# Zeros of the padded keys on two engines, later ones, and the fixed rows in two transfers: a two-layer kernel on Trainium2

## The chip, the cores and the metric

One Trainium2 chip, all 8 cores. Each core works on one of 8 sequences, with the same program and the same weights, and no core needs another. The metric is the device time in microseconds of the slowest core.

## The reference, cut to what matters

```python
x = L0_attn_x                                  # 8 x 512 x 128, float32
xn = _layernorm(x)
s = _L0_attn_ref(xn, Wq, Wk, Wv, Wo)           # 16 heads of 8, rotary positions, causal softmax
g = _silu(_L0_ffn_ref(xn, gate_w, expert_w))   # xn + the product with one of 8 experts (argmax of the gate)
x = x + s * g
xn = _layernorm(x)
s = _L1_attn_ref(xn, Wq, bq, Wk, bk, Wv, bv, Wo, bo, slopes)   # all keys, + slope * (key - query)
g = _silu(_L1_ffn_ref(xn, Wg, W1, W2))         # relu MLPs of width 256, the best 2 of 8 experts, weighted
x = x + s * g
```

## The kernel before

A core holds its sequence of 512 tokens in four blocks of 128, in two halves (`HALVES`). The 16 heads are taken in four groups of four (`GROUPS`, `MEMBERS`). Scores need full precision, so q and k are each split into a high and a low part; a product with a 0/1 matrix (`sel`, L770 and L771) lays the parts of a group's four heads out in 4 x 32 rows. For the keys this layout is padded: `k_heads` has, for each group and member, a block of 128 rows by 512 keys in which only the member's own 32 rows are filled and all others are zero, so that one product over 128 rows gives one head's scores. The zeros are written once, at the start, by ScalarE: eight steps `("zero", 0, g, i)`, each a cast of 128 x 1024 zeros from `warm_in` (L951). Four of each member's 32 rows hold fixed values, -1 for the rows that meet the query's maximum and the key's position for the slope (`fixed`): they are loaded into four rows of `x_mid` by a transfer on ScalarE's queue (L891, after half 1 of x on L890), cast to `fixed_r` by ScalarE (L895), and then copied into `k_heads` by four transfers on SyncE, one for each member and all groups (L682 to L686), once all zeros are written. The other key rows get there in one of two ways: for some groups ScalarE writes them itself (`placed_at_once`, L945), for the others it writes `k_rows` (L937) and SyncE moves them (`kz`, L698).

`v_ext` holds v for each head beside columns of ones that yield the softmax's sum. There is one for each layer; the ones of layer 0 are set by GpSimd (L1239), those of layer 1 by ScalarE (`("ones", 1)`, L954).

At the start SyncE issues half 0 of x and then the packs of weights in the order of `PACKS` (L674): qk, rope (the cos and sin table), rows, gatev, second (with the causal mask), expert0. The path of the data is: layer norm (`ln`, `xn`, L1083 to L1097) on VectorE and GpSimd, the transpose `xnT` (TensorE L731, copied by ScalarE L900), the projections (L741), the product with cos and sin on VectorE (L1115), the sum (L1122), the high part on ScalarE (L909), the low part on VectorE (L1128), `sel`, then the scores `s` (TensorE L787, causal mask and row maximum on VectorE L1171), `mx` on GpSimd (L1254), `mT`, the scores again, transposed (`st`, L803), exp on ScalarE (L974), the product with v (`pv`, L821), the copy `oc` (L983). Beside attention runs the feed-forward part: gate, the choice of experts, `ohT`, then the expert's 0/1 or weight row goes to HBM (L704) and back to all partitions (`bc`, L709), GpSimd multiplies xnT by it (`xe`, L1271), and TensorE does the product (`y0`, L863; in layer 1 `h` L877 and `y1` L886). "Filler" products of `warm_in` (`warm`, L734) are placed where the plan leaves TensorE idle.

The order of every engine's work is made by a list scheduler on the host while the kernel is built (`work`, `list_schedule`). Each step has an engine, a nominal duration, needs and a rank; nominal landing times of the loads stand in `LOADED`, ScalarE's first free moment for zeros in `ACT_FROM`, the time of a transfer in the `QUEUE` entries. At each point an engine takes, of the steps that could start within its `SLACK` of the soonest, the one with the lowest rank; a rank is the number from `RANK` less `path` times the length of what depends on the step. TensorE's results go to seven banks of PSUM, and `MOST` says how many banks a kind of result may hold at once: S the scores, T the transposed scores, O the accumulators of `pv`, Y those of the experts, W the rest. The engines then run their lists strictly in order, with semaphores for what the steps need, whatever the real times are. Filler is put in where the nominal gap is longer than `WARM_GAP`. The lines of the zero, fixed and ones steps in the scheduler:

```python
for i in range(2):
    add(("zero", 0, g, i), RANK["zero"] + 2 * g + i, [ACT_FROM], (ACT_E, 1.03))
add(("fixed", 0), RANK["fixed"], [(("zero", 0, g, i), ACT_E) for g in range(GROUPS) for i in range(2)], (SP, 0.7 * MEMBERS), (QUEUE, 2.3))
add(("ones", l), RANK["ones"][l], [], (POOL, 1.85) if l == 0 else (ACT_E, 1.85))
```

The first scores wait for the fixed rows (L777), each placed key for its group's zeros (L940), the moved keys for their groups' zeros (L692).

Of the kernel before, what the change touches and what calls it, by code (L numbers as in the profile page):

```python
# [5 lines left out]
F32 = mybir.dt.float32  # L6
# [7 lines left out]
P = 128  # L14
# [15 lines left out]
TERM_ROW, MAX_ROW, SLOPE_ROW = 0, 24, 26  # L30
FIXED_ROWS = 4
TERMS = (("hi", "hi"), ("hi", "lo"), ("lo", "hi"))

# [37 lines left out]
def placed_at_once(l, n, g, t):  # L71

    return n == "k" and ((t == 0 and g < 2) if l == 0 else (g, t) == (0, 1))


# [34 lines left out]
def place(t, kb):  # L110
# [11 lines left out]
          "expert0": 14.0, "w1": 45.0, "w2": 50.0}  # L122
ACT_FROM = 2.7
XE_FROM = 0.475
XE_EVERY = 0.718
GATE_OPS = (5, 16)
SHARE_OP = 12
WARM_GAP = 0.291
WARM_COLUMNS = 384
WARM_FROM, WARM_PRODUCT, COLD_PRODUCT = 1.2, 0.163, 0.3  # L130
SLACK = {PE: 0.012, ACT_E: 0.0, DVE: 0.0, POOL: 0.166, SP: 0.0}
STICK = 0.0
RANK = {
# [5 lines left out]
    "hid": 44.48, "slopes": -6.56, "gating": (-125.05, 112.6), "tail": (108.26, 265.01),  # L139
    "reader": (-75.76, 110.09), "piece": 20.91, "kz": (49.89, 134.55), "fixed": -118.35, "path": 55.89,  # L140
    "near": 28.26, "near_each": 7.71, "later": -41.95, "zero": 74.04, "ones": (-208.5, 180.2),
}


def work():
# [11 lines left out]
    for g in range(GROUPS):  # L157
        for i in range(2):
            add(("zero", 0, g, i), RANK["zero"] + 2 * g + i, [ACT_FROM], (ACT_E, 1.03))
    add(("fixed", 0), RANK["fixed"], [(("zero", 0, g, i), ACT_E) for g in range(GROUPS) for i in range(2)], (SP, 0.7 * MEMBERS), (QUEUE, 2.3))  # L160
    for l in LAYERS:
        add(("ones", l), RANK["ones"][l], [], (POOL, 1.85) if l == 0 else (ACT_E, 1.85))
        b, soon = RANK["layer"] * l, RANK["reader"][l]
# [23 lines left out]
        for t in PIECES[l]:  # L187
# [44 lines left out]
        for t in HALVES:  # L232
            piece = RANK["piece"] * t if l else RANK["later"] * t
            for g in range(GROUPS):
                for n in "qk":
                    r = b + (piece + RANK["chain"][l] + 2 if g == 0 else MEMBERS * g + RANK["sel"][l] + (0 if l else piece))
                    reader, split = sel_reader(n, g), placed_at_once(l, n, g, t)
                    each = (0.33 if reader == DVE else 0.26 if (l, n) == (1, "q") else 0.16) + 0.214
                    add(("sel", l, n, g, t), r, [(("lo", l, n, t), DVE), "rows"] + ([(("slopes", 1), DVE)] if (l, n) == (1, "q") else []),
                        (PE, 0.215),  # L240
                        (reader, MEMBERS * each + OVERLAP[reader] if split else each), reader=r + soon)
                    needs = todo[("sel", l, n, g, t), reader][1]
                    if split:
                        needs += [(("st", 0, g, 1, i, m), PE) for i in range(len(T_PARTS[0][1])) for m in range(MEMBERS)] if l else \
                                 [(("zero", 0, g, i), ACT_E) for i in range(2)]
# [6 lines left out]
                   [(("zero", 0, g, i), ACT_E) for g in moved for i in range(2)]  # L252
            add(("kz", l, t), b + piece + RANK["kz"][l], [(("sel", l, "k", g, t), ACT_E) for g in moved] + read,
                (SP, 0.7 * MEMBERS), (QUEUE, 2.3))
# [8 lines left out]
        for n, (t, g) in enumerate(sequence):  # L263
            pieces = key_pieces(l, t)
            rows = [(("fixed", 0), QUEUE), (("sel", l, "q", g, t), sel_reader("q", g))] + [(("sel", l, "k", g, piece), ACT_E) if placed_at_once(l, "k", g, piece) else (("kz", l, piece), QUEUE)
                                                               for piece in pieces]
# [70 lines left out]
BANKS = 7  # L337
MOST = {"S": 2, "T": 3, "W": 4, "O": 4, "Y": 2}

# [218 lines left out]
def two_layer_kernel(nc, x, packs, fixed, rows_dram, out):  # L558
    ctx = ExitStack()
    with ctx:  # L560
# [56 lines left out]
        def sig(engine, name, *kinds, per=1):  # L617
# [9 lines left out]
        fixed_loaded, fixed_cast = (ctx.enter_context(nc.semaphore(n)) for n in ("fixed_loaded", "fixed_cast"))  # L627
        fixed_in = ctx.enter_context(nc.semaphore("fixed_in"))
        out_stored = ctx.enter_context(nc.semaphore("out_stored"))
# [9 lines left out]
                     if not spread_near(l, t, e)}  # L639
        heads_zeroed = sig(ACT_E, "heads_zeroed", ("zero",))  # L640
        ones_set = [sig(engine, f"ones_set{l}", ("ones", l)) for l, engine in zip(LAYERS, (POOL, ACT_E))]
# [28 lines left out]
        def _(sp):  # L670
# [4 lines left out]
            for step in ORDER[SP]:  # L675
# [4 lines left out]
                if kind == "fixed":  # L680
                    sp.wait_ge(fixed_cast, 1)
                    sp.wait_ge(*heads_zeroed.at(last_of(ACT_E, [("zero", 0, g, i) for g in range(GROUPS) for i in range(2)])))  # L682
                    for m in range(MEMBERS):
                        rows = slice(ROWS * m + MAX_ROW, ROWS * m + MAX_ROW + FIXED_ROWS)
                        sp.dma_start(k_heads[rows, :, m, :].bitcast(F32), fixed_r[:].bitcast(F32).unsqueeze(1).to_broadcast([FIXED_ROWS, GROUPS, SEQ]))\
                          .then_inc(fixed_in, 16)  # L686
                elif kind == "kz":
# [3 lines left out]
                    if l == 0:  # L691
                        sp.wait_ge(*heads_zeroed.at(last_of(ACT_E, [("zero", 0, g, i) for g in moved for i in range(2)])))  # L692
                    else:
# [23 lines left out]
        def _(pe):  # L717
            pe.wait_ge(warm_set, 1)
            for step in ORDER[PE]:
# [168 lines left out]
        @block.scalar  # L888
        def _(act):
            act.dma_start(x_in[:, blocks_of(1)], x[:, blocks_of(1)]).then_inc(x_loaded[1], 16)  # L890
            act.dma_start(fixed_s, fixed).then_inc(fixed_loaded, 16)  # L891
            act.wait_ge(ident_step, 2)
# [3 lines left out]
            for step in ORDER[ACT_E]:  # L896
# [26 lines left out]
                elif kind == "sel":  # L923
# [9 lines left out]
                    else:  # L933
# [4 lines left out]
                        else:  # L938
                            if l == 0:
                                act.wait_ge(*heads_zeroed.at(last_of(ACT_E, [("zero", 0, g, i) for i in range(2)])))  # L940
                            else:
                                act.wait_ge(*W.filled(last_of(PE, [("st", 0, g, 1, i, m) for i in range(len(T_PARTS[0][1])) for m in range(MEMBERS)])))
# [4 lines left out]
                elif kind == "zero":  # L947
                    g, i = step[2:]
                    if step == steps_of(ACT_E, ("zero",))[0]:
                        act.wait_ge(warm_set, 1)  # L950
                    nc.scalar.copy(k_heads[:, g, 2 * i:2 * i + 2, :], warm_in[:].unsqueeze(1).to_broadcast([P, 2, SEQ])).then_inc(heads_zeroed.sem, 1)  # L951
                elif kind == "ones":
# [278 lines left out]
        def _(pool):  # L1231
# [117 lines left out]
```

## Time and profile before

| | us |
|---|---|
| median of 3 runs | 175.98 (174.75 to 176.6) |
| the profiled execution's own time | 174.83 |
| its spans, from a core's first to its last instruction | 169.4 to 172.9 |
| slowest core (1) | 172.9, TensorE's mean granted clock 0.980 |
| core 2 | 169.4, clock 0.990 |

All rows are of the slowest core, 1, unless a core is named. Times count from the core's first instruction. PE is TensorE, DVE VectorE, ACT ScalarE, POOL GpSimd, SP SyncE; PEld is TensorE's loading of weights, and a name with q is the engine's queue of issues. A clock of 1.00 is 2.4 GHz, 0.50 is 1.2 GHz.

### The profile page before, as it was taken

The numbers are of one execution on the slowest core, as the hardware profiler recorded it, in microseconds if no ns is written. First come the engines' busy times: TensorE is split into PE (matmuls) and PEld (weight loads), VectorE is DVE, ScalarE is ACT, GpSimd is POOL, SyncE is SP. The second block draws the span as 40 slices with busy tenths as digits, with TensorE's granted clock in tenths as the row PEclk, the third lists the DMA queues.
The fourth block names the chain that finished last, engine by engine and source line by source line (L and its number), as shares of the span: only waits on it lengthen the run. The fifth ranks groups of instructions, "written<-read, shape, count | busy, mean of one in ns | idle before, by whom it ended". The sixth has DMA issues, their size and how long they took to land.

```text
span 172.9 us, 4012 instructions; the slowest of 8 cores (169.4 to 172.9 us)
## 1 busy us (share of the span) xinstructions
PE 161.7 (94%) x1245; PEld 123.2 (71%) x1245; DVE 115.9 (67%) x359; ACT 107.4 (62%) x240; POOL 42.7 (25%) x83
## 2 busy tenths in 40 slices
PE   7739999988999999999999999999999999999992
PEld 3438677755667687776985887788968977887741
DVE  6417769883678999385538888699937874962041
ACT  4996786430417676786547439598457935893740
POOL 5300001649780332320141003910000000400020
PEclk9996999996999999999999999999999999999999
DMA  5960212999910000001330326000000000001000
GB/s 154 217 224 10 25 40 44 158 206 317 285 74 6 0 4 0 0 4 22 71 123 4 70 33 210 6 0 0 4 0 6 0 0 4 0 0 33 1 0 30
DMA packets 6202, 10.30 MB, mean 60 GB/s; under 512 B 748, under 2 KB 4188, under 8 KB 5928
## 3 DMA queue, kind: packets, MB, share of 16 engines
q1 hardware_dynamic: 6032, 9.93, 22.9%
q8 instruction: 11, 0.18, 0.4%
q10 hardware_dynamic: 152, 0.14, 0.2%
q14 instruction: 7, 0.06, 0.1%
HBM read 8.36 MB, written 0.29 MB: 50 GB/s over the span
## 4 chain that ended last, share of the span: by engine, by line
PE 81%; DVE 7%; ACT 6%; DMA 2%; issue 2%; POOL 1%; ACTq 0%; DVEq 0%
PE bank L803 15%; PE bank L787 14%; PE bank L821 14%; PE bank L877 8%; PE bank L886 8%; PE bank L863 5%; PE bank L741 4%; ACT k_heads L951 3%; PE bank L830 2%; DVE bank L1171 2%; PE bank L795 2%; PE bank L751 2%; PE warm_ps L734 2%; DMA x_mid<-in_fixed 2%; PE bank L847 1%
## 5 line engine op out<-in xcount | busy, mean ns | idle before, releaser
L974 ACT ACTIVATE probs<-bank 128x512 f32<-128x512 f32 (+1 forms) x112 | 55.9, 573 | 15.9 <-PE bank L803 12.2
L787 PE MATMUL bank<-k_heads,q_rows 128*128 128x512 f32 (+3 forms) x128 | 50.9, 437 | 0.0
L1174 DVE TENSOR_REDUCE row_max<-bank 128x1 f32<-128x512 f32 x64 | 42.1, 687 | 10.8 <-PE bank L787 10.4
L803 PE MATMUL bank<-q_maxed,k_heads 128*128 128x256 f32 x224 | 39.6, 287 | 0.0
L803 PEld LDWEIGHTS bank<-q_maxed,k_heads 128*128 128x128 f32 x224 | 35.5, 190 | 5.2 <-issue 1.5
L1171 DVE CUSTOM_DVE_ANT_0 bank<-bank,in_second_s 128x256 f32<-128x256 f32 (+1 forms) x64 | 29.9, 516 | 5.4 <-PE bank L787 5.3
L787 PEld LDWEIGHTS bank<-k_heads,q_rows 128*128 128x128 f32 x128 | 22.7, 192 | 5.4 <-issue 3.4
L821 PE MATMUL bank<-probs,v_ext 128*32 128x256 f32 (+1 forms) x448 | 25.6, 367 | 0.0
L1001 ACT ACTIVATE hid<-bank 128x256 f32<-128x256 f32 x32 | 12.4, 388 | 17.3 <-PE bank L877 16.7
L1254 POOL CAST max_part<-row_max 128x8 fp32r<-128x8 f32 x16 | 3.2, 198 | 78.4 <-DVE row_max L1174 46.5
L1271 POOL TENSOR_TENSOR spread<-xnT,spread 128x256 f32<-128x256 f32 (+1 forms) x20 | 18.5, 947 | 10.2 <-DMA spread<-expert_rows 7.7
L821 PEld LDWEIGHTS bank<-probs,v_ext 128*32 128x32 f32 x448 | 13.6, 109 | 9.3 <-issue 1.9
L886 PE MATMUL bank<-hid,in_w_s 128*128 128x256 f32 x64 | 18.8, 385 | 0.0
L877 PE MATMUL bank<-spread,in_w_s 128*128 128x256 f32 x64 | 18.1, 380 | 0.0
L734 PE MATMUL warm_ps<-warm_in 128*128 128x384 bf16 x61 | 15.4, 375 | 1.2 <-DVE warm_in L1018 1.2
L983 ACT COPY o_sb<-bank 128x256 f32<-128x256 f32 x16 | 6.0, 378 | 16.9 <-PE bank L821 16.9
L1263 POOL TENSOR_SCALAR_AFFINE_SELECT probs<-probs 128x512 f32<-128x512 f32 x16 | 10.0, 647 | 9.1 <-ACT probs L974 9.1
L877 PEld LDWEIGHTS bank<-spread,in_w_s 128*128 128x128 f32 x64 | 11.1, 190 | 1.1
L886 PEld LDWEIGHTS bank<-hid,in_w_s 128*128 128x128 f32 x64 | 10.6, 189 | 1.4 <-ACT hid L1001 0.5
L863 PE MATMUL bank<-spread,in_expert_s 128*128 128x512 f32 x16 | 9.4, 675 | 1.6 <-POOL spread L1271 1.6
L734 PEld LDWEIGHTS warm_ps<-warm_in 128*128 128x128 bf16 x61 | 6.1, 110 | 5.8 <-issue 2.6
L1179 DVE TENSOR_TENSOR q_maxed<-bank,q_rows 128x256 fp32r<-128x256 f32 x16 | 6.7, 418 | 5.2 <-PE bank L795 5.1
(123 smaller groups left out, 184.5 us busy)
## 6 DMA issues: line engine op xcount, KB each, us to landing
spread<-expert_rows SPq DMA_DIRECT2D x8, 256.0 KB, 7.8
in_w_s<-in_w SPq DMA_DIRECT2D x2, 1024.0 KB, 13.3
spread<-expert_rows SPq DMA_DIRECT2D x12, 128.0 KB, 5.4
k_heads<-k_rows SPq DMA_DIRECT2D x8, 96.0 KB
in_second_s<-in_second SPq DMA_DIRECT2D x1, 645.5 KB, 9.7
in_rope_s<-in_rope SPq DMA_DIRECT2D x1, 512.0 KB, 7.5
in_expert_s<-in_expert SPq DMA_DIRECT2D x1, 512.0 KB, 10.5
k_heads<-k_rows SPq DMA_DIRECT2D x4, 72.0 KB
```

Of the source, the lines that this page charges most:

```text
L734: pe.matmul(warm_ps[:, 0:WARM_COLUMNS], warm_in[:, 0:P], warm_in[:, 0:WARM_COLUMNS], start=True, stop=True)
L787: mm = pe.matmul(bank[:, c:c + n], q_rows[:, g, P * qb:P * qb + P], k_heads[:, g, m, 0:n], start=True, stop=True)
L803: mm = pe.matmul(bank[:, c:c + queries(t, q0)], k_heads[:, g, m, P * kb:P * kb + P], q_maxed[:, g, q0:HCOLS * (t + 1)], start=True, stop=True)
L821: mm = pe.matmul(bank[ROWS * m:ROWS * m + ROWS, HCOLS - n:HCOLS], v_ext[l][:, kb, MEMBERS * g + m, :], probs_of(l, g, t)[:, i, m, c:c + n] ...
L863: pe.matmul(bank[:], col["expert0"][:, D * e:D * e + D], spread[e][:], start=e == 0, stop=e == E - 1)\
L877: pe.matmul(bank[:, 0:HCOLS], col["w1"][:, c], spread[e][:, cols_of(t)], start=True, stop=True).then_inc(full, 1)
L886: pe.matmul(bank[:, 0:HCOLS], col["w2"][:, c], hid_of(t, e, f)[:], start=first, stop=last).then_inc(y1_step.sem, 1)
L974: nc.scalar.activation(probs_of(l, g, t)[:, i, m, 0:n], W.bank(step)[:, 0:n], ACT.Exp, scale=1.0 / SQRT_DK)\
L1001: nc.scalar.activation(hid_of(t, e, f)[:], W.bank(step)[:, 0:HCOLS], ACT.Relu).then_inc(W.free_sem(step), 1)
L1171: ins = dve.tensor_tensor_reduce(out=scores, in0=scores, in1=col["causal"][:, SEQ - n:SEQ], scale=1.0, scalar=LOWEST, op0=ALU.add, op1=ALU ...
L1174: ins = dve.tensor_reduce(most, scores, AX.X, ALU.max)
L1271: nc.gpsimd.tensor_tensor(spread[e][:, c], xnT[l][:, c], spread[e][:, c], ALU.mult).then_inc(xe_done.sem, 1)
```

## The change

- The zeros of groups 0 and 1 stay on ScalarE (four steps of 128 x 1024). Those of groups 2 and 3 become one memset each of 128 x 2048 on GpSimd, free to start once GpSimd has done the layer norm of the second half.
- The ones of layer 1 need, in the plan, that the keys of group 1, half 0 are placed; what the engine itself waits for is as before.
- The fixed rows go in two parts of four transfers each: part 0 for group 0, part 1 for groups 1 to 3, each after its own groups' zeros. The scores of a group in layer 0 wait for their part only. 
- On ScalarE's queue the load of the fixed rows is issued ahead of half 1 of x.
- In the plan: `ACT_FROM` 2.7 becomes 4.0, the transfer of the experts' rows 5.2 becomes 7.6 in layer 0 and 5.3 in layer 1, the issue of a fixed transfer 0.7 becomes 0.75, `WARM_GAP` 0.291 becomes 0.232; other slacks (ScalarE 0.097, all others 0); `MOST` has O 3 for 4 and Y 3 for 2; and all ranks are other numbers.

```diff
+FIXED_FOR = ((0,), (1, 2, 3))
...
+def zero_steps(g):
+    return [(ACT_E, ("zero", 0, g, i)) for i in range(2)] if g < 2 else [(POOL, ("zero", 0, g, None))]
+def fixed_with(g):
+    return next(n for n, groups in enumerate(FIXED_FOR) if g in groups)
...
-ACT_FROM = 2.7
+ACT_FROM = 4.0
...
-WARM_GAP = 0.291
+WARM_GAP = 0.232
...
-SLACK = {PE: 0.012, ACT_E: 0.0, DVE: 0.0, POOL: 0.166, SP: 0.0}
+SLACK = {PE: 0.0, ACT_E: 0.097, DVE: 0.0, POOL: 0.0, SP: 0.0}
...
-    "piece": 20.91, "kz": (49.89, 134.55), "fixed": -118.35, "path": 55.89,
+    "piece": 73.09, "kz": (66.55, 119.68), "fixed": -184.77, "path": 50.22, "near": -38.16, "near_each": 24.75,
...
-        for i in range(2):
-            add(("zero", 0, g, i), RANK["zero"] + 2 * g + i, [ACT_FROM], (ACT_E, 1.03))
-    add(("fixed", 0), RANK["fixed"], [(("zero", 0, g, i), ACT_E) for g in range(GROUPS) for i in range(2)], (SP, 0.7 * MEMBERS), (QUEUE, 2.3))
+        for engine, step in zero_steps(g):
+            add(step, RANK["zero"] + 2 * g + (step[3] or 0), [ACT_FROM] if engine == ACT_E else [(("ln", 0, 1), POOL)],
+                (engine, 1.03 if engine == ACT_E else 1.85))
+    for n, groups in enumerate(FIXED_FOR):
+        add(("fixed", 0, n), RANK["fixed"] + n, [(step, engine) for g in groups for engine, step in zero_steps(g)], (SP, 0.75 * MEMBERS), (QUEUE, 2.3))
...
-        add(("ones", l), RANK["ones"][l], [], (POOL, 1.85) if l == 0 else (ACT_E, 1.85))
+        add(("ones", l), RANK["ones"][l], [(("sel", 0, "k", 1, 0), ACT_E)] if l else [], (POOL, 1.85) if l == 0 else (ACT_E, 1.85))
...
-                    (SP, 2.9 if e == (NEAR if spread_near(l, t, 0) else 0) else 0.47), (QUEUE, 5.2))
+                    (SP, 2.9 if e == (NEAR if spread_near(l, t, 0) else 0) else 0.47), (QUEUE, (7.6, 5.3)[l]))
...
-MOST = {"S": 2, "T": 3, "W": 4, "O": 4, "Y": 2}
+MOST = {"S": 2, "T": 3, "W": 4, "O": 3, "Y": 3}
...
                 if kind == "fixed":
                     sp.wait_ge(fixed_cast, 1)
-                    sp.wait_ge(*heads_zeroed.at(last_of(ACT_E, [("zero", 0, g, i) for g in range(GROUPS) for i in range(2)])))
+                    groups = FIXED_FOR[step[2]]
+                    for g in groups:
+                        engine = zero_steps(g)[0][0]
+                        sp.wait_ge(*heads_zeroed[engine].at(last_of(engine, [s for _, s in zero_steps(g)])))
                     for m in range(MEMBERS):
                         rows = slice(ROWS * m + MAX_ROW, ROWS * m + MAX_ROW + FIXED_ROWS)
-                        sp.dma_start(k_heads[rows, :, m, :].bitcast(F32), fixed_r[:].bitcast(F32).unsqueeze(1).to_broadcast([FIXED_ROWS, GROUPS, SEQ]))\
-                          .then_inc(fixed_in, 16)
+                        sp.dma_start(k_heads[rows, groups[0]:groups[-1] + 1, m, :].bitcast(F32),
+                                     fixed_r[:].bitcast(F32).unsqueeze(1).to_broadcast([FIXED_ROWS, len(groups), SEQ]))\
+                          .then_inc(fixed_in[step[2]], 16)
...
-                    if step == steps_of(PE, ("s",))[0]:
-                        pe.wait_ge(fixed_in, 16 * MEMBERS)
+                    if l == 0:
+                        pe.wait_ge(fixed_in[fixed_with(g)], 16 * MEMBERS)
...
         def _(act):
+            act.dma_start(fixed_s, fixed).then_inc(fixed_loaded, 16)
             act.dma_start(x_in[:, blocks_of(1)], x[:, blocks_of(1)]).then_inc(x_loaded[1], 16)
-            act.dma_start(fixed_s, fixed).then_inc(fixed_loaded, 16)
...
+                elif kind == "zero":
+                    nc.gpsimd.memset(k_heads[:, step[2]].rearrange("p m n -> p (m n)").bitcast(F32), 0.0).then_inc(heads_zeroed[POOL].sem, 1)
```

The waits for zeros of the placed and the moved keys name the engine of each group in the same way.

## Rows read from the trace of the kernel before

**Rows 1.** The page's head and first part: span, TensorE's busy time.

```profile
span 172.9 us, 4012 instructions; the slowest of 8 cores (169.4 to 172.9 us)
...
PE 161.7 (94%) x1245; PEld 123.2 (71%) x1245; DVE 115.9 (67%) x359; ACT 107.4 (62%) x240; POOL 42.7 (25%) x83
```

**Rows 2.** The chain that ended last, 1 to 16 us: start, length, what.

```profile
1.22 2.70 DMA x_mid<-in_fixed
3.94 0.62 ACT fixed_r L895
4.56 1.81 ACT v_ext L954
6.37 4.72 ACT k_heads L951 x5
...
11.50 4.29 PE bank L741 x12
```

**Rows 3.** The timeline, 0 to 24 us: start, length, engine, line, operation.

```profile
0.78 0.40 ACTq L890 DMA_DIRECT2D x_in<-in_x  x1
...
1.31 1.80 POOL L1239 MEMSET v_ext<- 128x2048 f32 x1
...
1.68 0.43 SPq L674 DMA_DIRECT2D in_rope_s<-in_rope  x1
...
3.57 0.43 SPq L674 DMA_DIRECT2D in_expert_s<-in_expert  x1
...
4.66 1.42 POOL L1245 TENSOR_TENSOR ln_rstd<-ln_var,neg_half 128x2 f32<-128x2 f32 x2 [1.55 <-DVE ln_var L1090]
...
5.42 1.31 DVE L1097 TENSOR_SCALAR xn<-x_in,ln_mv,ln_rstd 128x128 f32<-128x128 f32 x4
...
6.28 0.38 PE L731 MATMUL bank<-ident,xn 128*128 128x128 f32 x2
...
12.28 0.85 DVE L1115 TENSOR_TENSOR probs<-bank,in_rope_s 128x256 f32<-128x256 f32 x2 [5.56 <-PE bank L741]
...
15.07 3.28 SPq L685 DMA_DIRECT2D k_heads<-fixed_r  x4
...
22.77 0.43 DVE L1171 CUSTOM_DVE_ANT_0 bank<-bank,in_second_s 128x256 f32<-128x256 f32 x1 [1.79 <-PE bank L787]
```

**Rows 4.** Windows, core 1: stretch, length, busy by engine, granted clock, DMA share.

```profile
7.50:11.50 4.00, 0.03 (x2) 0.03 (x1) 0.00 (x0) 4.00 (x6) 0.00 (x0) 1.00 0.95 301
11.50:17.00 5.50, 5.50 (x22) 4.73 (x23) 3.56 (x10) 4.10 (x7) 0.00 (x0) 0.69 0.08 28
...
20.50:21.50 1.00, 1.00 (x8) 0.61 (x7) 0.48 (x2) 0.96 (x4) 0.00 (x0) 1.00 0.22 25
...
22.80:31.00 8.20, 7.88 (x64) 6.28 (x63) 7.92 (x48) 5.58 (x17) 1.50 (x6) 1.00 0.31 53
...
37.60:39.70 2.10, 0.47 (x3) 0.17 (x3) 0.97 (x4) 1.08 (x3) 1.40 (x2) 1.00 1.03 294
39.70:43.30 3.60, 3.59 (x9) 2.46 (x10) 1.47 (x4) 0.24 (x1) 3.52 (x5) 0.54 1.05 324
```

**Rows 5.** The chain that ended last, around 38 us.

```profile
38.31 1.27 POOL spread L1271
...
39.71 1.76 PE bank L863 x2
```

**Rows 6.** Windows, core 2, one stretch of rows 4.

```profile
39.70:43.30 3.60, 3.60 (x20) 2.55 (x19) 2.91 (x11) 1.79 (x5) 3.60 (x5) 1.00 1.00 357
```

**Rows 7.** The page's DMA issues: count, KB of each, us to landing.

```profile
spread<-expert_rows SPq DMA_DIRECT2D x8, 256.0 KB, 7.8
...
in_rope_s<-in_rope SPq DMA_DIRECT2D x1, 512.0 KB, 7.5
in_expert_s<-in_expert SPq DMA_DIRECT2D x1, 512.0 KB, 10.5
```

**Rows 8.** Waits, longest first: total us, times, longest.

```profile
ACT o_sb L983 <- PE bank L821: 16.9, 12, 3.3
```

More of the change, by code:

```diff
@@ L127 @@
 SHARE_OP = 12
-WARM_GAP = 0.291
+WARM_GAP = 0.232
 WARM_COLUMNS = 384
 WARM_FROM, WARM_PRODUCT, COLD_PRODUCT = 1.2, 0.163, 0.3
-SLACK = {PE: 0.012, ACT_E: 0.0, DVE: 0.0, POOL: 0.166, SP: 0.0}
-STICK = 0.0
+SLACK = {PE: 0.0, ACT_E: 0.097, DVE: 0.0, POOL: 0.0, SP: 0.0}
+STICK = 0
 RANK = {
[5 rows of a table removed]
-    "hid": 44.48, "slopes": -6.56, "gating": (-125.05, 112.6), "tail": (108.26, 265.01),
-    "reader": (-75.76, 110.09), "piece": 20.91, "kz": (49.89, 134.55), "fixed": -118.35, "path": 55.89,
-    "near": 28.26, "near_each": 7.71, "later": -41.95, "zero": 74.04, "ones": (-208.5, 180.2),
[5 rows of a table added]
+    "slopes": 75.15, "gating": (-56.85, 169.32), "tail": (115.8, 191.56), "reader": (-84.46, 77.16),
+    "piece": 73.09, "kz": (66.55, 119.68), "fixed": -184.77, "path": 50.22, "near": -38.16, "near_each": 24.75,
+    "later": -28.64, "zero": 81.97, "ones": (-260.41, 220.46),
 }
@@ L244, in work @@
                         needs += [(("st", 0, g, 1, i, m), PE) for i in range(len(T_PARTS[0][1])) for m in range(MEMBERS)] if l else \
-                                 [(("zero", 0, g, i), ACT_E) for i in range(2)]
+                                 [(step, engine) for engine, step in zero_steps(g)]
                     elif n == "k" and l == 1:
@@ L251, in work @@
             read = [(("st", 0, g, 1, i, m), PE) for g in moved for i in range(len(T_PARTS[0][1])) for m in range(MEMBERS)] if l else \
-                   [(("zero", 0, g, i), ACT_E) for g in moved for i in range(2)]
+                   [(step, engine) for g in moved for engine, step in zero_steps(g)]
             add(("kz", l, t), b + piece + RANK["kz"][l], [(("sel", l, "k", g, t), ACT_E) for g in moved] + read,
@@ L264, in work @@
             pieces = key_pieces(l, t)
-            rows = [(("fixed", 0), QUEUE), (("sel", l, "q", g, t), sel_reader("q", g))] + [(("sel", l, "k", g, piece), ACT_E) if placed_at_once(l, "k", g, piece) else (("kz", l, piece), QUEUE)
+            rows = [(("fixed", 0, fixed_with(g)), QUEUE), (("sel", l, "q", g, t), sel_reader("q", g))] + [(("sel", l, "k", g, piece), ACT_E) if placed_at_once(l, "k", g, piece) else (("kz", l, piece), QUEUE)
                                                                for piece in pieces]
@@ L627, in two_layer_kernel @@
         fixed_loaded, fixed_cast = (ctx.enter_context(nc.semaphore(n)) for n in ("fixed_loaded", "fixed_cast"))
-        fixed_in = ctx.enter_context(nc.semaphore("fixed_in"))
+        fixed_in = [ctx.enter_context(nc.semaphore(f"fixed_in{n}")) for n in range(len(FIXED_FOR))]
         out_stored = ctx.enter_context(nc.semaphore("out_stored"))
@@ L639, in two_layer_kernel @@
                      if not spread_near(l, t, e)}
-        heads_zeroed = sig(ACT_E, "heads_zeroed", ("zero",))
+        heads_zeroed = {e: sig(e, f"heads_zeroed_{e}", ("zero",)) for e in (ACT_E, POOL)}
         ones_set = [sig(engine, f"ones_set{l}", ("ones", l)) for l, engine in zip(LAYERS, (POOL, ACT_E))]
@@ L691, in _ @@
                     if l == 0:
-                        sp.wait_ge(*heads_zeroed.at(last_of(ACT_E, [("zero", 0, g, i) for g in moved for i in range(2)])))
+                        for g in moved:
+                            engine = zero_steps(g)[0][0]
+                            sp.wait_ge(*heads_zeroed[engine].at(last_of(engine, [s for _, s in zero_steps(g)])))
                     else:
@@ L939, in _ @@
                             if l == 0:
-                                act.wait_ge(*heads_zeroed.at(last_of(ACT_E, [("zero", 0, g, i) for i in range(2)])))
+                                engine = zero_steps(g)[0][0]
+                                act.wait_ge(*heads_zeroed[engine].at(last_of(engine, [s for _, s in zero_steps(g)])))
                             else:
@@ L950, in _ @@
                         act.wait_ge(warm_set, 1)
-                    nc.scalar.copy(k_heads[:, g, 2 * i:2 * i + 2, :], warm_in[:].unsqueeze(1).to_broadcast([P, 2, SEQ])).then_inc(heads_zeroed.sem, 1)
+                    nc.scalar.copy(k_heads[:, g, 2 * i:2 * i + 2, :], warm_in[:].unsqueeze(1).to_broadcast([P, 2, SEQ]))\
+                      .then_inc(heads_zeroed[ACT_E].sem, 1)
                 elif kind == "ones":
```

10 rows, old and new, of the table RANK are left out of this document.

## The prediction

> **What bounds the kernel now.** I read the page's head first [rows 1]: the matmuls are busy 94% of the slowest core's span of 172.9 us. So only two kinds of edit can pay: less time in which TensorE is idle, at half clock or on filler, or a shorter chain at a place where it has nothing else to do. Then the chain that ended last, from its start [rows 2]. For 11.1 us it holds no matmul: the transfer of the fixed rows (2.70 us), their cast (0.62), the ones (1.81), five pieces of zeros (4.72); only then do the first projections run. The timeline of the start shows what these held up [rows 3]. TensorE's transposes of the first half start at 6.28 and take 0.38, so xnT could have been copied at about 6.7. ScalarE copied it at 11.00 (6.28 + 4.81, less the overlap), as ones and zeros stood before it in ScalarE's order. The first product with cos or sin on VectorE is at 12.28, the first score reduced at 22.77.
>
> The windows show the price on TensorE [rows 4]: from 7.5 to 11.5 it is busy 0.03 us, and in the 5.5 us after that its granted clock is 0.69 in the mean, so a part of them at 1.2 GHz. From 22.8 to 31 VectorE is busy 7.92 of 8.2 us and ScalarE 5.58: there the scores' reduction is the bound. Later the chain meets one more stretch that is not TensorE's [rows 5]: GpSimd multiplies the second expert's spread rows only at 38.31, when their transfer is in, and the product for it starts at 39.71. By the windows TensorE idles 1.63 us before it (2.10 less 0.47) and then runs 3.6 us at 0.54 of its clock [rows 4]. Core 2 has none of it [rows 6]: 3.60 us at 1.00, and its span is 169.4.
>
> **The change, part by part.** The profiled execution took 174.83 us, 1.9 more than the slowest span; I sum against it. It is 1.15 below the median of 175.98.
>
> *ScalarE's start.* Removed ahead of the xnT copy: the ones, 1.81 on the chain. Of eight pieces of zeros four stay on ScalarE, at 4.72 / 5 = 0.94 each; groups 2 and 3 go to GpSimd. The fixed rows' transfer is now issued first on ScalarE's queue, at 0.78 and not 1.22: landing at 0.78 + 2.70 = 3.5, cast until 4.1, so zeros from about 4.0, the number that the planner now has. Its sum says that xnT is ready at 6.88 (x at 3.9, steps of 0.95, 0.72, 0.6, 0.22 and their delays), and that after three pieces of 0.925 ScalarE is free at 6.78; the slack of 0.097 just fails to reach 6.88, so the fourth piece goes first. Copy at 4.0 + 4 x 0.94 = 7.8, against 11.00: 3.2 us earlier. The half of x that now comes second on that queue starts about 0.4 later; VectorE takes it up only after the first half's statistics, and at most 0.3 shows, in a half that is not the first on the chain.
>
> *What is late next.* The cos and sin table: issued at 1.68, 7.5 to land [rows 3, 7], so 9.2. VectorE starts at about 9.2 and not at 12.28: 3.1 earlier. The four projections that fit the banks run from 8.2 to 9.9, so TensorE does not idle 4 us, and the half clock of the stretch from 11.5 goes as well. That stretch lost (1 - 0.69) x 5.5 = 1.7 us of TensorE's work, of which VectorE's own work (16 operations of about 0.42) hides some. Start: 3.1 from the table plus 1.3 of the 1.7 = 4.4 us. Bounds: 1.8 (only the ones leave the path, something else holds the rest) and 4.8 (3.1 + 1.7). I take 4.4, near the upper end, since each wait in between is known. First score on VectorE: 22.77 - 4.4 = 18.4.
>
> *Two memsets on GpSimd.* The trace has no memset of k_heads there, but one of v_ext, 128 x 2048 of the same width, 1.80 us [rows 3]. Two from the end of the second rstd (4.66 + 1.42 = 6.08): until 9.7. GpSimd has nothing else until the first maxima after 18, and ScalarE's placed keys need only groups 0 and 1. Cost 0; if the cover fails, the transfer of the moved keys waits, which in the kernel before is issued at 22. VectorE's normalising of the second half (1.31 us for four, from 5.42) overlaps the first memset: 0 from the memset of 1.80 beside VectorE's work at the start, and up to 1.8 if one shuts the other out, of which what the table hides stays hidden; I take 0. The Trainium skill speaks against me here: SBUF — State Buffer, "Who interferes with whom", says that a tensor_scalar from SBUF to SBUF may take the port pair that VectorE shares with GpSimd, and that the loser waits for the whole instruction. By that rule the second half's two operations end near 8.5 and its xnT near 9.3; with the first half's four projections already ahead of it the sum would be some 0.5 us worse, 169.9 instead of 169.4.
>
> *The fixed rows in two parts.* Before: four issues from 15.07 in 3.28 us, 0.82 each, 128 KB that move at 25 GB/s, still at 20.5 to 21.5 [rows 3, 4]. After: eight issues, 6.6 us of SP. Part 0 needs the zeros of group 0 (5.9), issued 5.9 to 9.2; part 1 needs GpSimd (9.7), issued until 13.1. Behind it on SP stand the moved keys and the experts' rows, due after 15, so the 3.3 us more cost 0. Ahead of both are the loads, the last issued at 3.57 with 10.5 to land [rows 3, 7]: 14.1. 32 KB at 25 GB/s is 1.3 us, so part 0 is in at 10.5 if nothing holds it and at 15.4 if all the loads go first; 96 KB more is 3.9: part 1 at 17.0 or 19.3. I take the later ends, as the loads are issued on the same queue. Scores of group 0 start at about 17.5, those of group 1 some 2.6 us later (four reductions at the planner's 0.65). Covers of 2 and 0.8 us: cost 0; if the transfers are slower, the rival below. The Trainium skill, DMA: Bandwidth & Descriptors, "Queues, rings and completion order", says that each DMA engine takes one queue's descriptors in order. By that rule it is the later end, and the first scores have 2 us to spare; by the earlier end they would have 7. The total is the same by both, but only by the rule is rival (a) near.
>
> *The ones, later.* About 1.9 us on ScalarE after the second group's keys, and the planner puts so low a step into ScalarE's first gap. In 22.8 to 31 ScalarE has 2.6 us free [rows 4] while VectorE bounds. Between 0 and 1.8; I take 0.3.
>
> *Transfer of the experts' rows, 7.6 for 5.2.* Measured 7.8 [rows 7]. TensorE's and GpSimd's orders now put the experts' products later, so other products fill what is the stall of [rows 4, 5]. On core 1 it costs 1.6 idle + 0.46 x 3.6 = 1.7 at half clock, 3.3; on core 2 nothing. The slowest core decides, and another core may meet another such stretch, so of 3.3 I take 2.0; bounds 0 and 3.3.
>
> *A new order everywhere.* All ranks, slacks and bank limits change, so most of the 150 us after the start is ordered anew. The later experts' products push silu, the gate and the end of layer 0 back. No row prices it; nearest are the difference between cores, 3.5 us, and the stall's 3.3, both also the other way. I take 0.7 of loss, between -3 and +6.
>
> Sum: 172.9 - 4.4 - 2.0 + 0.3 + 0.7 = 167.5, plus 1.9 = **169.4 us**. I do not add the 1.15 to the median: part of that scatter is the stall that goes.
>
> **Rivals.**
> (a) The fixed rows hold the first scores. If part 0 comes near 21 (its four rows pass behind loads and keys, or move slower than 25 GB/s), the start gains 1.8 and not 4.4: 169.4 + 2.6 = 172.0. For: they end at 21.5 in the trace, just before the first score. Against: they are issued 9 us earlier, and part 0 is a quarter of the bytes.
> (b) The change does not free the start: ScalarE's copy still stands late, or the idle moves to between 8 and 12 and half clock stays. Gain 0.5 to 1.8 of 4.4: about 173.2. Against: only four pieces are left to ScalarE.
> (c) The new order eats the gain: it loses 6 where I take 0.7, 174.7. For: work is dense at 94%, and the order was drawn for other numbers. Against: the times that it assumes are nearer the measured ones.
> (d) Slower. The accumulators of attention go from four banks to three. A group's products then wait until the group three before has been copied out. ScalarE's copies follow the products (16.9 us of idle before 12 of them, on these products [rows 8]), 0.38 us each. If TensorE waits at each of the 16 groups for a copy and its way back, 0.5 us, it is 8 us: 177.4. It decides once three groups are in flight at a time. Against: the copy comes right after its group, so mostly one or two are held.
>
> **How the numbers follow.** Forecast 0.68 (its own range 166.0 to 171.8: start 3.6 to 4.8, stall 0 to 3.3, the rest), (a) 0.12, (b) 0.07, (c) 0.08, (d) 0.05. A measurement of this kernel tells about 1% from no change, 174.2 to 177.7. Faster: 0.68 + 0.11 + 0.04 + 0.02 = 0.85. Same: 0.01 + 0.03 + 0.05 = 0.09. Slower: 0.05 + 0.01 of (c) = 0.06. The range 165.5 to 174.5 leaves out (d), most of (c), a little of (b) and of the forecast below 165.5, about 0.18.
>
> **What would show it.** Right: xnT copied at 7.8, VectorE's first product with the table at 9.2 to 9.6, no idle of 4 us on TensorE and no half clock in 11.5 to 17; two memsets of 1.8 on GpSimd ending near 9.7; first score on VectorE at 17.5 to 19.5; the ones in a ScalarE gap after 18; no idle of TensorE over 1 us before an expert's product; all later marks 4 to 7 us earlier. Wrong: first score after 20.5 with TensorE waiting on the fixed rows (a); the copy after 9 (b); a start 4 us earlier whose lead shrinks between 40 and 100 us (c); products of probabilities and v waiting on ScalarE's copies (d).

## The result and the profile after

The changed kernel takes 181.61 us (median of 4 runs, 180.45 to 182.49) against 175.37 of the kernel before beside it: ratio 1.034, 95% interval 1.023 to 1.045. It is slower; 169.4 and "faster" were forecast. In some executions the cores of one die run at a lower clock and the time is longer: the medians here count them, the ratios do not, so a ratio can differ a little from that of the medians. The page's head and parts 1 and 2 of the changed kernel, slowest core, here core 4:

```profile
span 178.7 us, 4042 instructions; the slowest of 8 cores (174.3 to 178.7 us)
...
PE 165.4 (93%) x1250; PEld 127.1 (71%) x1250; DVE 116.8 (65%) x359; ACT 103.9 (58%) x236; POOL 46.5 (26%) x85
...
PE   7489999909999999999999999999999999999992
PEclk9858999985999999999699999999999999999999
DMA  4961024999300000000460026300000000001000
```

Where the kernel before had one slice of low clock near 40 us, this one has an empty slice of TensorE (the 0 at 35.7 to 40.2) with half clock behind it, one more dip near 87 us, and the half clock of the start is still there (against [rows 1, 4]).

The start, from the chain that ended last (start, length, what):

```profile
1.39 5.61 DMA x_in<-in_x
...
7.02 0.49 DVE ln_stat L1103 x2
...
8.76 1.87 DVE xn L1117 x2
...
10.70 0.66 PE bank L749 x2
11.36 0.96 PE warm_ps L752 x3
12.32 2.57 PE bank L759 x6
```

ScalarE's zeros have left the chain, as they should against [rows 2]; what takes their place is the second half of x, which lands 5.61 us after its issue (in the kernel before 3.0, issued at 0.78), and VectorE's normalising. The timeline shows the same stretch by engine:

```profile
3.80 3.88 ACT L970 CAST k_heads<-warm_in 128x1024 fp32r<-128x1024 bf16 x4
...
5.88 9.33 SPq L700 DMA_DIRECT2D k_heads<-fixed_r  x8
...
8.67 3.69 POOL L1261 MEMSET k_heads<- 128x2048 f32 x2
8.76 1.86 DVE L1117 TENSOR_SCALAR xn<-x_in,ln_mv,ln_rstd 128x128 f32<-128x128 f32 x2 [0.33 <-POOL ln_rstd L1267]
9.02 0.37 ACT L918 COPY xnT<-bank 128x256 f32<-128x256 f32 x1 [1.34 <-PE bank L749]
...
11.40 0.37 ACT L918 COPY xnT<-bank 128x256 f32<-128x256 f32 x1 [2.00 <-PE bank L749]
...
12.11 3.65 PE L759 MATMUL bank<-xnT,in_qk_s 128*128 128x256 f32 x10
13.29 0.42 DVE L1135 TENSOR_TENSOR probs<-bank,in_rope_s 128x256 f32<-128x256 f32 x1 [2.67 <-PE bank L759]
...
22.79 0.43 DVE L1191 CUSTOM_DVE_ANT_0 bank<-bank,in_second_s 128x256 f32<-128x256 f32 x1
...
25.63 1.93 ACT L974 ACTIVATE v_ext<-warm_in 128x2048 f32<-128x2048 bf16 x1
25.75 0.48 SPq L722 DMA_DIRECT2D expert_rows<-ohT  x1
```

The four zeros run at 3.80 to 7.68, just as forecast, but xnT of half 0 is copied only at 9.02 and that of half 1 at 11.40. While GpSimd's two memsets run, VectorE's two operations on xn take 1.86 us together instead of 0.60: against [rows 3], where four take 1.31. The projections start at 12.11, the first product with the table at 13.29, the first score at 22.79: nothing gained on the slowest core (22.77 before). Over the cores the first score is at 19.1 to 23.0; before it was at 22.6 to 24.0. The clock divides the cores: between 9.5 and 16 us it is 1.00 on cores 0 and 3, whose first scores are at 19.1 and 19.7, and 0.50 to 0.74 on the other six, whose first scores are at 21.9 to 23.0.

The larger loss comes later. The chain, SyncE's issues and TensorE's record around 35 us:

```profile
32.81 6.73 DMA k_heads<-k_rows
...
39.79 0.76 PE bank L805
```

```profile
27.40 2.72 SPq L727 DMA_DIRECT2D spread<-expert_rows  x6
...
30.30 3.29 SPq L716 DMA_DIRECT2D k_heads<-k_rows  x4
...
33.64 1.04 SPq L727 DMA_DIRECT2D spread<-expert_rows  x2
...
39.79 0.76 PE L805 MATMUL bank<-k_heads,q_rows 128*128 128x512 f32 x1 [4.41 <-DMA k_heads<-k_rows]
```

The keys of half 1 are moved by four transfers issued at 30.30 to 33.59. They stand behind the rows of experts 0 to 5 on SyncE (256 KB each), and are in at 39.5 (32.81 + 6.73), though they are only 384 KB. TensorE has nothing that it may do before the scores of half 1: 4.41 us idle here, 3.1 to 5.5 on the eight cores, and the granted clock falls after it. In the kernel before the keys' transfers were issued ahead of those of experts 1 to 7, which follow from 31.01:

```profile
27.24 0.34 SPq L709 DMA_DIRECT2D spread<-expert_rows  x1
...
27.69 3.28 SPq L698 DMA_DIRECT2D k_heads<-k_rows  x4
```

The windows of core 4 (columns as in [rows 4]):

```profile
31.00:37.60 6.60, 4.36 (x54) 3.18 (x52) 4.68 (x28) 2.40 (x7) 5.84 (x11) 1.00 1.00 266
37.60:43.30 5.70, 3.51 (x9) 2.42 (x10) 1.37 (x4) 0.98 (x2) 2.28 (x2) 0.59 1.02 272
43.30:47.00 3.70, 3.70 (x17) 3.08 (x15) 2.02 (x6) 1.01 (x3) 0.99 (x2) 0.70 0.75 294
...
80.00:100.00 20.00, 19.66 (x132) 14.71 (x131) 11.65 (x49) 10.92 (x32) 4.71 (x7) 0.91 0.25 48
```

Idle and clock together, as an estimate: 4.41 + (1 - 0.59) x (5.7 - 2.2, as the first 2.2 are idle) + (1 - 0.70) x 3.7 = 7.0 us; the old stall of 3.3 [rows 4, 5] is gone in return, as the plan meant. The 0.91 in 80 to 100 is 0.09 x 20 = 1.8 us more. That is 7.0 - 3.3 + 1.8 = 5.5, against a span that is 5.8 longer. It compares the slowest core of each kernel, which are two different cores.

### The profile page after: what moved, and what is told of

Same layout as the page of the kernel before. It is cut to its first block, busy times and chain, and to the rows that moved or that the text cites. A ratio compares the mean times of both kernels' runs of the same rounds, so it can differ in the third digit from the quotient of the medians.

```text
span 178.7 us, 4042 instructions; the slowest of 8 cores (174.3 to 178.7 us)
## 1 busy us (share of the span) xinstructions
PE 165.4 (93%) x1250; PEld 127.1 (71%) x1250; DVE 116.8 (65%) x359; ACT 103.9 (58%) x236; POOL 46.5 (26%) x85
## 4 chain that ended last, share of the span: by engine, by line
PE 73%; DVE 13%; DMA 7%; ACT 2%; issue 2%; SPq 1%; POOL 1%; ACTq 0%; DVEq 0%
PE bank L805 14%; PE bank L821 13%; PE bank L839 11%; PE bank L895 8%; PE bank L904 8%; PE bank L881 5%; DVE bank L1191 4%; DMA k_heads<-k_rows 4%; DMA x_in<-in_x 3%; PE bank L759 2%; PE warm_ps L752 2%; PE bank L848 2%; DVE xn L1117 2%; PE bank L865 1%; PE bank L813 1%
## 5 line engine op out<-in xcount | busy, mean ns | idle before, releaser
L805 PE MATMUL bank<-k_heads,q_rows 128*128 128x512 f32 (+3 forms) x128 | 51.5, 438 | 4.5 <-DMA k_heads<-k_rows 4.4
L821 PE MATMUL bank<-q_maxed,k_heads 128*128 128x256 f32 x224 | 41.0, 293 | 0.0
L821 PEld LDWEIGHTS bank<-q_maxed,k_heads 128*128 128x128 f32 x224 | 36.4, 194 | 5.9 <-issue 2.2
L805 PEld LDWEIGHTS bank<-k_heads,q_rows 128*128 128x128 f32 x128 | 23.2, 194 | 9.2 <-issue 7.4
L1021 ACT ACTIVATE hid<-bank 128x256 f32<-128x256 f32 x32 | 11.9, 387 | 16.6 <-PE bank L895 16.1
L752 PE MATMUL warm_ps<-warm_in 128*128 128x384 bf16 x66 | 16.8, 377 | 1.3 <-DVE warm_in L1038 1.3
L895 PEld LDWEIGHTS bank<-spread,in_w_s 128*128 128x128 f32 x64 | 12.0, 199 | 1.4
L904 PEld LDWEIGHTS bank<-hid,in_w_s 128*128 128x128 f32 x64 | 11.2, 194 | 1.6 <-ACT hid L1021 0.5
L1214 DVE RECIPROCAL o_rcp<-bank 128x8 f32<-128x8 f32 x16 | 3.2, 202 | 12.1 <-PE bank L848 12.1
L752 PEld LDWEIGHTS warm_ps<-warm_in 128*128 128x128 bf16 x66 | 6.7, 111 | 5.8 <-issue 2.2
```

Source lines behind the costliest of these rows:

```text
L752: pe.matmul(warm_ps[:, 0:WARM_COLUMNS], warm_in[:, 0:P], warm_in[:, 0:WARM_COLUMNS], start=True, stop=True)
L805: mm = pe.matmul(bank[:, c:c + n], q_rows[:, g, P * qb:P * qb + P], k_heads[:, g, m, 0:n], start=True, stop=True)
L821: mm = pe.matmul(bank[:, c:c + queries(t, q0)], k_heads[:, g, m, P * kb:P * kb + P], q_maxed[:, g, q0:HCOLS * (t + 1)], start=True, stop=True)
L895: pe.matmul(bank[:, 0:HCOLS], col["w1"][:, c], spread[e][:, cols_of(t)], start=True, stop=True).then_inc(full, 1)
L904: pe.matmul(bank[:, 0:HCOLS], col["w2"][:, c], hid_of(t, e, f)[:], start=first, stop=last).then_inc(y1_step.sem, 1)
L1021: nc.scalar.activation(hid_of(t, e, f)[:], W.bank(step)[:, 0:HCOLS], ACT.Relu).then_inc(W.free_sem(step), 1)
```

## The experiments

Each compares with the kernel before on the same chip; "the changed kernel" is the one of the diff above.

**1. The moved keys early.** After the lists are made, the changed kernel gets:

```diff
 ORDER, BANK_OF = list_schedule()
+ORDER[SP].remove(("kz", 0, 1))
+ORDER[SP].insert(ORDER[SP].index(("bc", 0, 0, 0)) + 1, ("kz", 0, 1))
```

> The changed kernel with one thing moved: on SyncE the transfer of the moved keys of half 1 is issued right after the first expert's rows, as in the kernel before, and not behind six of them; the lists of all other engines stay. Theory A (this place in SyncE's list is what costs the time): TensorE's idle of 3.1 to 5.5 us before the scores of half 1 on every core goes, and with it the half clock from 37 to 47 us; 181.6 becomes 175 to 177, and the first scores stay where they are (19.7 to 23.0). Theory B (the new order of all engines is worse in many places, the wait is one of them): the experts' rows now come 3.3 us later, the idle moves to their products, and the time stays at 180 to 182.

174.46 us, ratio 0.990 (0.984 to 0.996): 4.3% below the changed kernel's ratio, by one place in one queue. SyncE's rows on its slowest core:

```profile
27.75 0.35 SPq L729 DMA_DIRECT2D spread<-expert_rows  x1
...
28.28 3.29 SPq L718 DMA_DIRECT2D k_heads<-k_rows  x4
...
31.61 4.09 SPq L729 DMA_DIRECT2D spread<-expert_rows  x7
```

No core waits for the moved keys any more; four wait 0.5 to 1.4 us for an expert's rows. Theory A holds, and B's idle moved only to that extent.

**2. Half 1 of x first.**

```diff
         def _(act):
-            act.dma_start(fixed_s, fixed).then_inc(fixed_loaded, 16)
             act.dma_start(x_in[:, blocks_of(1)], x[:, blocks_of(1)]).then_inc(x_loaded[1], 16)
+            act.dma_start(fixed_s, fixed).then_inc(fixed_loaded, 16)
```

> The changed kernel with the order of the two transfers on ScalarE's queue as before: half 1 of x first, the fixed rows second. Theory A (the lost start is the late half of x, which VectorE's list takes up ahead of normalising half 0): VectorE's statistics of half 1 run at 4.2 to 4.9 again and not at 4.7 to 7.0, xnT of half 0 is copied at 7.7 to 8.2, the first score comes 1 to 2 us earlier than 21.9, and the time falls by 1 to 2 us, as all later marks hang on it. Theory B (the start is set by the fixed rows or by TensorE's list): first score unchanged within 0.5, time unchanged.

181.58 us, 1.028 (1.014 to 1.042): no gain that can be told. The statistics are early again (4.1 to 5.1), as A says, but the first score is at 18.6 to 22.3, from core to core. The profile says why. VectorE and GpSimd on the slowest core:

```profile
5.35 1.43 POOL L1267 TENSOR_TENSOR ln_rstd<-ln_var,neg_half 128x2 f32<-128x2 f32 x2 [2.22 <-DVE ln_var L1110]
6.11 4.30 DVE L1117 TENSOR_SCALAR xn<-x_in,ln_mv,ln_rstd 128x128 f32<-128x128 f32 x4
...
6.72 3.55 POOL L1261 MEMSET k_heads<- 128x2048 f32 x2
```

With x early, GpSimd reaches its memsets early too, and they now hit VectorE's operations on xn worse: 4.30 us for four on seven of the eight cores. Neither theory had this.

**3. The memset after the normalising.** The changed kernel with

```diff
                 elif kind == "zero":
+                    pool.wait_ge(*xn_done.at(("xn", 0, 1)))
                     nc.gpsimd.memset(...)
```

> The changed kernel with one more wait: GpSimd starts the first memset of the keys only when VectorE has normalised half 1. Theory A (the memset shuts VectorE out while it runs): the last operations that write xn take 0.34 each and not 1.79, xnT of half 1 is copied about 1.4 us earlier, the first score 1 us earlier, the time falls by 0.5 to 1.5 us. Theory B (the 1.79 is a wait of another kind in the record, say for the rstd): they stay at 1.79 and nothing moves.

176.81 us, 1.013 (1.002 to 1.024), about 2% below the changed kernel (the intervals just touch) and more than expected. The group of these operations in the changed kernel and in this one (ns least, median, most):

```profile
L1117 DVE TENSOR_SCALAR xn<-x_in,ln_mv,ln_rstd x4: 340/970/1792, 7.8 to 9.0; 128x128 f32<-128x128 f32 x4
```

```profile
L1117 DVE TENSOR_SCALAR xn<-x_in,ln_mv,ln_rstd x4: 340/342/347, 6.7 to 7.9; 128x128 f32<-128x128 f32 x4
```

And the start that was forecast appears:

```profile
7.67 0.60 DVE L1117 TENSOR_SCALAR xn<-x_in,ln_mv,ln_rstd 128x128 f32<-128x128 f32 x2 [0.33 <-POOL ln_rstd L1268]
7.76 0.37 ACT L918 COPY xnT<-bank 128x256 f32<-128x256 f32 x1
...
8.33 3.55 POOL L1262 MEMSET k_heads<- 128x2048 f32 x2 [0.70 <-DVE xn L1117]
...
8.70 0.37 ACT L918 COPY xnT<-bank 128x256 f32<-128x256 f32 x1 [0.56 <-PE bank L749]
8.98 2.32 PE L759 MATMUL bank<-xnT,in_qk_s 128*128 128x256 f32 x10
9.69 1.28 DVE L1135 TENSOR_TENSOR probs<-bank,in_rope_s 128x256 f32<-128x256 f32 x3 [1.42 <-PE bank L759]
10.89 0.41 DVE L1142 TENSOR_TENSOR probs<-probs 128x256 f32<-128x256 f32 x1
```

First score at 17.5 to 19.0 on all cores. VectorE's products with the table at 9.69 take 1.28 for three, no longer than elsewhere, while the same memset runs: it holds up the tensor_scalar from SBUF to SBUF, not these. The sum of two SBUF operands at 10.89 is not held either (0.41). The wait for the moved keys is still 3.0 to 5.5 us.

**4. The kernel before with its keys late.** To the kernel before:

```diff
 ORDER, BANK_OF = list_schedule()
+ORDER[SP].remove(("kz", 0, 1))
+ORDER[SP].insert(ORDER[SP].index(("bc", 0, 0, 5)) + 1, ("kz", 0, 1))
```

> The kernel before with one thing moved: the transfer of the moved keys of half 1 stands behind the rows of six experts on SyncE, as in the changed kernel. Theory A: TensorE idles 3 to 5 us before the scores of half 1 and runs at half clock after it; 175.4 becomes 179 to 182, the whole loss of the change in one line. Theory B: the experts' rows come 3.3 us earlier and TensorE's existing stall before their second product (0 to 1.8 us and half clock) goes, so that the time stays within 1.5 us of 175.4.

182.59 us, 1.037 (1.023 to 1.051). The waits of core 7, the slowest, from 28 to 50 us (total, times, longest):

```profile
...
PE bank L789 <- DMA k_heads<-k_rows: 4.1, 1, 4.1
```

Seven of eight cores idle 3.5 to 5.1 us at this place. One step moved in SyncE's list of the kernel before makes a loss of the same size as the whole change.

**5. All three edits on the changed kernel:** the diffs of 1, 2 and 3 together.

> The changed kernel with all three edits: the moved keys of half 1 right after the first expert's rows, half 1 of x first on ScalarE's queue, the first memset on GpSimd after VectorE has normalised half 1. Theory A (these three places hold all that went wrong): first score at 17.4 to 18.5 on every core, no idle of 3 us or more on TensorE before the scores of half 1, 168 to 171 us, faster than both kernels. Theory B (part of the loss lies in the new order later on): the start comes out as in A, but the time stays at 172 or more.

170.35 us, 0.969 (0.963 to 0.975). First scores at 17.9 to 18.7; one core still waits 0.8 us for the keys, five 0.4 to 1.2 for an expert's rows. Faster than both kernels, as A says.

**6. Two of them, x second:** the diffs of 1 and 3.

> The changed kernel with two of the three edits: the moved keys early and the memset after the normalising, half 1 of x still second on ScalarE's queue. Against the kernel with all three it prices the late half of x once the memset is out of the way. Theory A (it costs what it comes late): VectorE's statistics of half 1 at 4.5 to 6.6, first score 0 to 1.3 us later from core to core, 0.5 to 1.5 us slower than with all three. Theory B (the cos and sin table hides it): the same time as with all three, within 0.5.

170.80 us, 0.969 (0.962 to 0.976), first scores at 17.7 to 18.6: the same as in 5. Theory B: once the memset is out of the way, the late half of x is hidden. Experiment 1 lacks only the memset's wait, so 0.990 against 0.969 is a second price of the memset: again about 2%.

**7. The kernel before with the new nominal times.**

```diff
-                    ... (QUEUE, 5.2))
+                    ... (QUEUE, (7.6, 5.3)[l]))
```

> The kernel before with two numbers of the plan changed and nothing else: the nominal transfer of the experts' rows 7.6 for 5.2 in layer 0, 5.3 in layer 1. In the order that this gives, the moved keys of half 1 stand behind the rows of four experts instead of one. Theory A (the longer nominal time itself puts the keys back, and that costs time): idle of 2 to 4 us on TensorE before the scores of half 1, 177 to 181 us. Theory B (numbers nearer the measured ones help, the loss comes from the other ranks): the stall before the second expert's product goes, 172 to 175 us.

179.76 us, 1.022 (1.015 to 1.028). The longer nominal time alone moves the keys behind four experts and costs 2%, with whatever else it reorders. Four of the eight cores wait 2.3 to 4.2 us for them, four do not: less than behind six experts, more than behind one.

**8. The structure without the new numbers.** The changed kernel with edits 2 and 3, and `RANK`, `SLACK`, `MOST` and the 5.2 of the kernel before. The plan itself then puts the keys behind expert 0.

> The structural part of the change alone, mended: zeros on two engines, fixed rows in two parts, ones later, with the waits of the run before last for the memset and half 1 of x first; but ranks, slacks, bank limits and the transfer of the experts' rows as in the kernel before. The moved keys of half 1 then stand behind the first expert's rows by the plan itself. Theory A (the structure is worth the start, the new numbers of the plan are worth nothing or less): 167 to 171 us, at or below the kernel with all three edits. Theory B (the new ranks are needed for the new structure): 172 us or more, with the time lost in the order after 40 us.

170.00 us, 0.966 (0.959 to 0.972). The page and the timeline of its slowest core:

```profile
span 166.7 us, 4038 instructions; the slowest of 8 cores (164.0 to 166.7 us)
...
PE 160.6 (96%) x1248; PEld 123.4 (74%) x1248; DVE 115.1 (69%) x359; ACT 103.7 (62%) x236; POOL 46.3 (28%) x85
...
PEclk9999999999999999996999999999999999999999
```

```profile
5.23 1.31 DVE L1117 TENSOR_SCALAR xn<-x_in,ln_mv,ln_rstd 128x128 f32<-128x128 f32 x4
...
6.59 3.55 POOL L1262 MEMSET k_heads<- 128x2048 f32 x2 [0.70 <-DVE xn L1117]
8.08 0.62 ACT L918 COPY xnT<-bank 128x256 f32<-128x256 f32 x2
...
18.00 0.42 DVE L1191 CUSTOM_DVE_ANT_0 bank<-bank,in_second_s 128x256 f32<-128x256 f32 x1
...
22.24 0.35 SPq L727 DMA_DIRECT2D spread<-expert_rows  x1
...
22.77 3.29 SPq L716 DMA_DIRECT2D k_heads<-k_rows  x4
```

On this core the clock is full until 74 us, xnT copied at 8.08, first score at 18.00. No core waits for keys or experts' rows. With the keys in the same place, the new ranks are worth nothing that shows against the old ones (0.966 here and 0.969 in experiment 5, intervals that overlap). The two memsets, begun 0.7 us later than GpSimd could, cost nothing that shows.

**9. The fixed rows in one part,** in kernel 8.

```diff
-FIXED_FOR = ((0,), (1, 2, 3))
+FIXED_FOR = ((0, 1, 2, 3),)
```

> The last kernel (old plan numbers, mended structure) with the fixed rows in one part again: four transfers for all groups, after all zeros; every other engine's list stays. It prices the split. Theory A (the split is not needed, as in the prediction the first part had 2 us to spare): zeros end near 11.5 on GpSimd, four issues until 15, landed before 18 or little after, first score still at 17.7 to 18.6, time within 1% of 170.0. Theory B (rival (a): the fixed rows would hold the first scores): first score at 19 to 21, 1 to 2.5 us slower.

170.56 us, 0.976 (0.968 to 0.984); first scores at 18.0 to 19.0. The ratio is 1% above kernel 8's, with intervals that overlap, so a cost of that size stays open; the first score moves by 0.3 us or so. Even in one part the fixed rows do not hold the first scores as rival (a) has it.

**10. The ones at the head again,** in kernel 8.

```diff
-        add(("ones", l), RANK["ones"][l], [(("sel", 0, "k", 1, 0), ACT_E)] if l else [], ...)
+        add(("ones", l), RANK["ones"][l], [], ...)
```

> The same kernel with the ones of layer 1 at the head of ScalarE's list again. It prices the ones' place: their 1.9 us ahead of the zeros. Theory A (the prediction's term): xnT of half 0 is copied at 9.5 to 10.2 and not 7.8 to 8.6, VectorE's first product with the table follows it at 10.8 and not 9.5, first score 1.2 to 1.9 us later, 171 to 172 us. Theory B (the time after the first score has slack, and the ones cost as much where they are now): 170.0 within 0.5.

173.98 us, 0.991 (0.987 to 0.995): about 2.5% slower than kernel 8 by the ratios, and 2.0% by the medians against experiment 9, which ran on the same chip. xnT is copied at 9.6 to 10.3, 1.8 later, the first score at 19.5 to 23.5, 1.6 to 4.9 later from core to core. TensorE now waits 2.1 to 3.4 us for xnT. The clock again divides the cores: between 10 and 15.5 us it is 1.00 on cores 1, 2, 3 and 6, whose ten projections take 2.40 us and whose first scores are at 19.5 to 20.0, and about 0.69 on the others, with 3.3 to 4.1 us and 21.6 to 23.5. The length of the wait alone does not tell which: core 0 waited 2.06 us and fell, core 1 waited 2.70 and did not.

## Why the prediction was wrong, point by point

**ScalarE's start: right.** Zeros at 3.80 to 7.68 against 4.0 to 7.8 forecast. The chain of ones and zeros left the path.

**The half of x that comes second: mis-sized.** I gave it 0.3 at most, "in a half that is not the first on the chain". VectorE's last statistics began at 4.7 to 7.0 instead of 4.2 to 4.9, by core from no later to 2.2 us later. VectorE's list has the statistics of half 1 before the normalising of half 0, so this half was on the chain after all: on the slowest core the statistics came 2.1 later, and xnT of half 0 was copied at 9.02, 1.3 us after ScalarE's zeros had ended. Experiment 2 shows that the order on ScalarE's queue makes it late; that the first transfers of the weights, now ahead of it, are the reason was not separated. Experiment 6 shows that it is hidden once the memset is out of the way.

**Two memsets on GpSimd: the step failed.** I priced what they do to VectorE at 0, with an upper end of 1.8, from a memset beside VectorE's memset, which reads nothing. Measured: an operation of 0.34 becomes 1.79; the two of half 1 take 1.86, on one core 3.61, and all four 4.30 in experiment 2. The rule that I cited against myself, of the Trainium skill, SBUF — State Buffer, "Who interferes with whom", says that a tensor_scalar from SBUF to SBUF may wait for the whole GpSimd instruction. This trace agrees: 1.79 us beside a memset that ran from 8.67, two in 3.69. The price was more than the 0.5 that I worked out, since TensorE's list has the projections behind the transpose of half 1. I had half 0's projections "already ahead of it"; the lists run in order, and they were not. Three filler products, 0.96 us of the chain, stand there too, and on six cores the clock was at 0.50 to 0.74 just then, while in experiment 3 it was 1.00 on every core between 9.5 and 12 us. Experiment 3 puts the whole at about 2% of the time, and so does experiment 6 against 1.

**Table, projections, first score: right once the two faults are out.** Experiments 3, 5 and 8 give 8.1 to 9.7 for the projections' start and 17.5 to 19.0 for the first score; forecast were 8.2 and 18.4.

**The fixed rows: right.** Eight issues took 9.3 us on the slowest core and not 6.6, but neither part held the scores, and one part does nearly as well (experiment 9). **The ones: right in sign.** In their new place, 25.63, they cost nothing that shows; in the old one 2 to 2.5% (experiment 10).

**Transfer of the experts' rows, 7.6 for 5.2: the step that failed and decided the sign.** I took 2.0 us of gain for it, between 0 and 3.3. I wrote that TensorE's and GpSimd's orders would put the experts' products later, and that the stall of [rows 5] would go. It went. I did not ask what the number does to SyncE, where the same step is issued: a step with a longer path behind it gets a lower rank, so the experts' rows passed the moved keys, and the keys are what the whole second half of attention waits for. I had even named both as "behind it on SP", but only to say that the fixed rows cost them nothing; which of the two would go first was no term of my sum. Experiments 1, 4 and 7 show it both ways: without this the changed kernel gains 4.3%, with it the kernel before loses 3.7%, and the two numbers alone cost 2%. The number did not act alone, though. In the lists that the scheduler makes, the old ranks with 7.6 put the keys behind four experts' rows, the changed kernel with 5.2 puts them behind three, and only new ranks and 7.6 together behind six. What the ranks' share costs was not run.

**The new order: nothing beyond the place of the keys.** My term of 0.7, and rival (c) with 6 us through silu and the gate, named the wrong place: the main loss was before them. Rival (d), the accumulators, did not show: with new and with old ranks and bank limits the time is the same in experiments 5 and 8. The start gained 0.9 us in the median of the cores (first score 22.85 before, 21.92 after), as much as rival (b) has, but its cause, ScalarE, was not the one: the copy after 9 shows on the slowest core alone, and the zeros were done by then. None of my rivals had the moved keys, and the 0.06 for slower was far too little for a change that draws every list anew.

What stays open: the dip of the clock near 87 us on six of the eight cores of the changed kernel (0.91 or less in 80 to 100). Kernel 8 has one too on three cores, in 75 to 79 us (0.57 to 0.74). What sets it off was not tried.

## What to carry to other kernels

A nominal time in a planner is not only a time: it makes that step, and what leads to it, more urgent in every list, so after such an edit compare the lists of the queues too, and look for what the step has overtaken. In a queue of transfers the cheap one that much waits for goes ahead of the bulky ones; 384 KB behind 1.5 MB landed 6 us after their last issue and cost TensorE both the wait and its clock. And a cover that rests on "the engine is free" must also ask whom it shuts out: here a memset moved to GpSimd was free only where VectorE was not running a tensor_scalar within SBUF.

## What the hardware showed that I had not expected

- A GpSimd memset of 128 x 2048 floats holds up VectorE's tensor_scalar on SBUF operands for its whole length: 0.34 us becomes 1.79, and 3.53 behind both memsets (experiment 2). VectorE's products with an operand in PSUM ran beside the same memset at 0.42, and its sum of two SBUF operands at 0.41 (experiment 3).
- Half 1 of x, 128 KB, lands 3.0 us after its issue at 0.78 and up to 5.6 after an issue at 1.39, though it is on another engine's queue than the weights, whose first transfers were issued at 1.25 and 1.70. That they are what holds it back was not separated.
- The price of the moved keys' place is graded: behind one expert's rows no wait, but for 0.8 us on one core of experiment 5; behind four 0 to 4.2 us; behind six 3.1 to 5.5 in the changed kernel, and 0 to 5.1 in experiment 4.
- After TensorE's waits at the start some cores stay at a clock of 1.00 and others run at 0.50 to 0.74 for some us, and these have the first score 1.6 to 4.0 us later (the changed kernel and experiment 10).
